# Sender rows kept in SBUF, attention rows scattered into a dense table, softmax on 80 partitions

## The diff under test

- `edge_messages` gathers the sender rows into one tile `x_rows` of 40 x 512 floats per partition, which stays in SBUF; the table `x_edges` is no longer stored, nor loaded by e1. In e1 the compact add and the normalisation work in place on `x_rows`.
- `node_mlp` stores its result twice, as `x2` and `x2_attended`.
- `edge_attend` adds the node's row of `x2` to its sums by an indirect DMA and scatters the last row of each node into `x2_attended`, in place of adding the bias and storing the compact table `attended`.
- e3 gathers from `x2_attended` and `node_conv1` loads it plainly; both add the bias `bo` on VectorE, and the indirect add of `attended` is gone from both.
- The softmax runs on 80 partitions (8 heads x 10 chunks of 512 positions). A first pair of scans gives each chunk's ends, TensorE turns them, short scans carry them between the chunks, and a second pair of scans starts from what was carried. The key comparisons and the split of `wo` are made during `edge_logits`, which no longer turns its logits.

```diff
     # edge_sums
             def add_sums(i, s):
+                if in_order:
+                    hold(pool, comp_ready, i * S + s + 1, held)
...
+                nc.gpsimd.indirect_dma_start(g.x_rows[:, i * S + s, :] if in_order else x[s][:, :], None, comp, bass.IndirectOffsetOnAxis(comp_idx[:, s:s + 1], 0),
                                              bounds_check=last_sum, compute_op=ALU.add).then_inc(got_c[s], 16)
-            skewed(pool, ET, ([] if in_order else [(0, gather)]) + ([(2, add_sums)] if normed else []), S)
+            skewed(pool, ET, ([] if in_order else [(0, gather)]) + ([(0, add_sums)] if in_order else []), S, peel=ET // S if in_order else 2)
...
+            def add_bias(i, s):
+                dve.wait_ge(got_x[s], i * 16 + 16)
...
+                nc.vector.tensor_tensor(x[s][:, :], x[s][:, :], bias_row[:, :], ALU.add).then_inc(biased, 1)
...
-            def load(i, s):
-                t = i * S + s
-                if later(i):
-                    sp.wait_ge(m_ready, t - S + 1)
-                sp.dma_start(x[s][:, :], rows[bass.ds(t * P, P), :]).then_inc(got_x[s], 16)
     # edge_logits: no turn_logits and keep_logits; in their place
+                nc.vector.scalar_tensor_tensor(g.logits[:, s, :, bass.ds(i, 1)].rearrange("p h c -> p (h c)"), dots[:, s, :], float(DK) ** -0.5,
...
     # edge_softmax
+            def both_ways(step, data, op0, op1, start, rows):
+                gate = g.gap if op0 == ALU.add else g.joined
+                nc.vector.tensor_tensor_scan(ahead[:, :], gate[:, 0:CHUNK], data, start, op0, op1)
+                nc.vector.tensor_tensor_scan(backwards(behind[:, :]), backwards(gate[:, 1:CHUNK + 1]), backwards(data),
+                                             start, op0, op1).then_inc(ends_ready, 1)
+                dve.wait_ge(ends_turned, step)
+                nc.vector.tensor_tensor_scan(before[:, 1:ROWS + 1], rows[:, 0, :], psE[:, 0, :], 0.0, op0, op1)
+                nc.vector.tensor_tensor_scan(backwards(after[:, 0:ROWS]), backwards(rows[:, 1, :]), backwards(psE[:, 1, :]),
+                                             0.0, op0, op1).then_inc(carry_ready, 1)
+                dve.wait_ge(carry_turned, step)
+                link(nc.vector.tensor_copy(carried[:, :], psC[:, :]))
+                nc.vector.tensor_tensor_scan(ahead[:, :], gate[:, 0:CHUNK], data, carried[:, 0:1], op0, op1)
+                link(nc.vector.tensor_tensor_scan(backwards(behind[:, :]), backwards(gate[:, 1:CHUNK + 1]), backwards(data),
+                                                  carried[:, 1:2], op0, op1))
...
     # edge_attend
-                nc.gpsimd.tensor_tensor(biased[s][:, :], sums[s][:, :], bias_row[:, :], ALU.add).then_inc(biased_ready, 1)
+            def add_x(i, s):
+                t = i * K + s
+                pool.wait_ge(emptied, t + 1)
+                nc.gpsimd.indirect_dma_start(sums[s][:, :], None, x, bass.IndirectOffsetOnAxis(g.src_row[:, 0, t:t + 1], 0),
+                                             bounds_check=last_row, compute_op=ALU.add).then_inc(added[s], 16)
+
+            def scatter(i, s):
+                t = i * K + s
+                pool.wait_ge(added[s], i * 16 + 16)
+                nc.gpsimd.indirect_dma_start(out, bass.IndirectOffsetOnAxis(g.end_row[:, t:t + 1], 0), sums[s][:, :], None,
+                                             bounds_check=last_row, oob_is_err=False).then_inc(stored[s], 16)
+
+            skewed(pool, ET, [(0, add_x), (2, scatter)], K, peel=ET // K)
...
-                    act.wait_ge(biased_ready, i * K + s - K + 1)
+                    act.wait_ge(stored[s], i * 16)
                 nc.scalar.activation(s_hi[s][:, :], ps[s][:, :], ACT.Copy).then_inc(s_high, 1)
     # node_mlp
+                for table in out:
+                    sp.dma_start(table[bass.ds(t * P, n), :], y[r][0:n, :]).then_inc(stored[r], 16)
     # node_conv1
-            def add_a(i, s):
-                pool.wait_ge(a_ready, i * S + s + 1)
-                hold(pool, got_x[s], i * 16 + 16, held)
-                nc.gpsimd.indirect_dma_start(xb[s][:, :], None, comp_a, bass.IndirectOffsetOnAxis(idx[:, 0, s:s + 1], 0),
-                                             bounds_check=last_sum, compute_op=ALU.add).then_inc(got_a[s], 16)
...
+            def add_bias(i, s):
+                dve.wait_ge(got_x[s], i * 16 + 16)
+                nc.vector.tensor_tensor(xb[s][:, :], xb[s][:, :], o_row[:, :], ALU.add).then_inc(biased, 1)
     # edge_messages
-            def store_x(i, s):
-                sp.wait_ge(got[s], i * 16 + 16)
-                sp.dma_start(x_edges[bass.ds((i * K + s) * P, P), :], x_in[s][:, :]).then_inc(x_stored[s], 16)
...
+                nc.gpsimd.indirect_dma_start(g.x_rows[:, t, :], None, x, bass.IndirectOffsetOnAxis(idx[:, s:s + 1], 0),
                                              bounds_check=last_row, oob_is_err=False).then_inc(got[s], 16)
```

More of the change, by code:

```diff
@@ L451, in split_weight, with edge_sums @@
     return (name, src.rearrange("(k p) n -> p k n", p=P), hi, lo)
-def edge_sums(nc, g, tag, rows, out, comp=None, comp_order=0, by_degree=False, normed=True, in_order=False, then=None):
+def edge_sums(nc, g, tag, rows, out, comp=None, comp_order=0, bias=None, by_degree=False, normed=True, in_order=False, then=None):
     S, B = 8, 4
@@ L465, in edge_sums @@
         sem = lambda n: nc.alloc_semaphore(f"{tag}_{n}")
-        x = [sb(f"x{s}", [P, D]) for s in range(S)]
+        x = [] if in_order else [sb(f"x{s}", [P, D]) for s in range(S)]
+        x_at = lambda i, s: g.x_rows[:, bass.ds(i * S + s, 1), :].rearrange("p a n -> p (a n)") if in_order else x[s][:, :]
         carry = [sb(f"carry{s}", [P, P]) for s in range(S)]
@@ L476, in edge_sums @@
         if normed:
-            lag = 8
+            lag = 6 if in_order else 8
             comp_idx = sb("comp_idx", [P, S], I32)
+            bias_row, bias_in, biased = sb("bias_row", [P, D]), sem("bias_in"), sem("biased")
             same = [sb(f"same{s}", [P, P]) for s in range(S)]
-            m = [sb(f"m{s}", [P, D]) for s in range(S)]
+            m = [] if in_order else [sb(f"m{s}", [P, D]) for s in range(S)]
             stats, mv = sb("stats", [P, S, 6]), sb("mv", [P, S, 2])
@@ L527, in stage @@
                                             0.0, None, ALU.add).then_inc(comp_ready, 1)
+            def add_bias(i, s):
+                dve.wait_ge(got_x[s], i * 16 + 16)
+                if isinstance(i, int) and i * S + s == 0:
+                    dve.wait_ge(bias_in, 16)
+                nc.vector.tensor_tensor(x[s][:, :], x[s][:, :], bias_row[:, :], ALU.add).then_inc(biased, 1)
             def measure(i, s):
                 t = i * S + s
-                dve.wait_ge(got_c[s], i * 16 + 16)
-                nc.vector.bn_stats(stats[:, s, :], x[s][:, :]).then_inc(measured, 1)
+                if bias is None:
+                    hold(dve, got_c[s], i * 16 + 16, held_dve)
+                else:
+                    dve.wait_ge(biased, t + 1)
+                nc.vector.bn_stats(stats[:, s, :], x_at(i, s)).then_inc(measured, 1)
             def aggregate(i, s):
@@ L575, in apply @@
                 t = i * S + s
-                act.wait_ge(coef_ready, t + 1)
-                if later(i):
-                    act.wait_ge(summed, t - S + 1)
-                nc.scalar.activation(m[s][:, :], x[s][:, :], ACT.Identity, bias=shift[:, s:s + 1],
+                if in_order:
+                    hold(act, coef_ready, t + 1, held_act)
+                else:
+                    act.wait_ge(coef_ready, t + 1)
+                    if later(i):
+                        act.wait_ge(summed, t - S + 1)
+                nc.scalar.activation(x_at(i, s) if in_order else m[s][:, :], x_at(i, s), ACT.Identity, bias=shift[:, s:s + 1],
                                      scale=(rdis if by_degree else rstd)[:, s:s + 1]).then_inc(m_ready, 1)
@@ L645, in load_weights @@
                     weights.load(sp)
-            skewed(sp, ET, ([(0, load)] if in_order else []) + [(0, load_weights), (lag, store)], S)
+            if bias is not None:
+                sp.dma_start(bias_row[:, :], bias_rows(bias)).then_inc(bias_in, 16)
+            skewed(sp, ET, [(0, load_weights), (lag, store)], S)
             for s in range(S):
@@ L654, with edge_logits @@
 DK = D // HEADS
-def edge_logits(nc, g, x, weights, biases, v_dram):
+CHUNK = 4 * P
+NCH = EPAD // CHUNK
+ROWS = HEADS * NCH
+def edge_logits(nc, g, x, weights, biases, v_dram, then):
     with ExitStack() as ctx:
@@ L665, in edge_logits @@
         w_parts = Weights(nc, ctx, split)
+        w_next = Weights(nc, ctx, then, w_parts.full[0:1])
         (_, _, wq_hi, wq_lo), (_, _, wk_hi, wk_lo), (_, _, wv_hi, wv_lo) = split
@@ L772, in step @@
                 last.then_inc(high, 1)
-                if exists(back(i, s, 3)[0]):
-                    keep_logits(*back(i, s, 3))
+                if isinstance(t, int) and t == K:
+                    w_next.highs(act)
```

(128 more changed lines are left out.)

170 lines of the change are left out of this document (59 added, 111 removed).

## What the kernel has to compute

```python
x = layernorm(x + messages(x, edges))        # segment sums over receivers
x = layernorm(x + mlp(x + segment_sum(x[src], dst)))
# attention: rows, cols = edge_index
logits = einsum('ehd,ehd->eh', q[rows] * scale, k[cols]) + att_bias     # 8 heads
p = exp(logits - segment_max(logits, rows)[rows])
att = p / segment_sum(p, rows)[rows]
x = layernorm(x + segment_sum(att * v[cols], rows) @ Wo + bo)
x = layernorm(x + conv2(relu(conv1(x, edges)), edges))
```

## Where the time went without the edit

| stage | from, to | length | PE | DVE | POOL | DMA share |
|---|---|---|---|---|---|---|
| edge_messages | 150 to 374 | 224 | 211.10 | 162.39 | 126.33 | 0.46 |
| e1 | 374 to 518 | 144 | 85.85 | 64.84 | 62.86 | 0.91 |
| node_mlp | 518 to 1081 | 563 | 487.43 | 422.65 | 356.81 | 0.69 |
| edge_logits | 1081 to 1474 | 393 | 370.82 | 204.53 | 80.75 | 0.29 |
| edge_softmax | 1474 to 1550 | 76 | 8.70 | 61.91 | 0.00 | 0.04 |
| edge_attend | 1550 to 1728 | 178 | 165.44 | 124.12 | 52.12 | 0.36 |
| e3 | 1728 to 1876 | 148 | 84.89 | 75.14 | 102.31 | 0.89 |
| node_conv1 | 1876 to 2264 | 388 | 285.68 | 204.43 | 244.63 | 1.05 |
| e4 | 2264 to 2350 | 86 | 60.71 | 48.16 | 42.40 | 0.78 |
| node_conv2 | 2350 to 2633 | 283 | 258.12 | 203.36 | 228.12 | 1.01 |

### Profiler output for the unedited kernel

How to read it: one execution, slowest core, us unless ns; L and a number is a source line. 1 busy time by engine, 2 the same in 40 slices (tenths; PEclk the granted TensorE clock), 3 DMA queues, 4 the chain that set the end, 5 groups by cost and what they waited for, 6 DMA issues and landing times. The chain is left out here.

```text
span 2632.9 us, 40562 instructions
## 1 busy us (share of the span) xinstructions
PE 2122.5 (81%) x10406; PEld 1713.3 (65%) x10406; DVE 1660.8 (63%) x4694; ACT 1155.6 (44%) x2341; POOL 1339.7 (51%) x1008
## 2 busy tenths in 40 slices
PE   6789967549999998699999349946388777669998
PEld 4667745437777777588888248834366655558877
DVE  5747744457888886455555767735355555447777
ACT  1456645426556564311111114435366666554444
POOL 1456634377777773222221003368476666358886
PEclk9889987869999998799999669979699999889999
DMA  1044459878787782422222013369899999689998
GB/s 34 12 142 155 150 160 237 213 151 174 159 177 157 163 179 61 176 86 88 85 88 68 28 56 128 126 168 249 198 271 284 279 285 279 192 291 281 319 319 257
DMA packets 249600, 455.82 MB, mean 173 GB/s; under 512 B 41347, under 2 KB 43725, under 8 KB 249244
## 3 DMA queue, kind: packets, MB, share of 16 engines
q0 software_dynamic: 88240, 177.74, 35.0%
q1 hardware_dynamic: 161260, 276.95, 30.1%
HBM read 297.08 MB, written 157.49 MB: 173 GB/s over the span
## 5 line engine op out<-in xcount | busy, mean ns | idle before, releaser
L619 PE MATMUL e_ps<-e_m,e_same 128*128 128x256 f32 x320 | 100.5, 443 | 124.9 <-DVE e_carry L548 119.6
L699 POOL DMA_INDIRECT el_xs<-x,el_idx x40 | 40.8, 1021 | 289.9 <-DVE el_idx L785 286.7
L957 POOL TENSOR_TENSOR ea_biased<-ea_sums,ea_bias_row 128x512 f32<-128x512 f32 x40 | 52.1, 1303 | 250.4 <-ACT ea_sums L1037 250.4
L771 ACT ACTIVATE el_xT_hi<-el_psT 128x512 fp32r<-128x512 f32 x80 | 43.5, 595 | 308.3 <-PE el_psT L745 308.3
L1208 POOL DMA_INDIRECT nm_u<-x_sums,nm_idx x79 | 127.0, 1607 | 95.8 <-issue 55.1
L1196 POOL DMA_INDIRECT nm_x<-messages,nm_idx x79 | 130.3, 1649 | 85.6 <-DMA nm_x<-in_x_dram 68.9
L1461 POOL DMA_INDIRECT n_x<-attended,n_idx x79 | 122.3, 1548 | 99.5 <-issue 38.1
L619 PEld LDWEIGHTS e_ps<-e_m,e_same 128*128 128x128 f32 x320 | 63.5, 213 | 155.8 <-DVE e_carry L548 126.2
L1637 POOL DMA_INDIRECT n_v<-conv_sums,n_idx x79 | 123.6, 1564 | 49.5 <-DMA n_v<-conv_hidden 25.4
L624 PE MATMUL e_ps<-e_sums,e_carry 128*128 128x256 f32 x468 | 133.0, 410 | 15.7 <-ACT e_sums L587 15.7
L1467 POOL DMA_INDIRECT n_v<-x_sums,n_idx x79 | 122.3, 1549 | 44.3 <-issue 13.7
(11 more groups left out here) (328 smaller groups left out, 7022.7 us busy)
## 6 DMA issues: line engine op xcount, KB each, us to landing
n_x<-x SPq DMA_DIRECT2D x156, 256.0 KB, 9.4
x_sums<-e_sums SPq DMA_DIRECT2D x80, 256.0 KB, 4.4
nm_x<-in_x_dram SPq DMA_DIRECT2D x78, 256.0 KB, 4.5
x<-nm_y SPq DMA_DIRECT2D x78, 256.0 KB, 8.5
x<-n_x SPq DMA_DIRECT2D x78, 256.0 KB, 10.8
conv_hidden<-n_gz SPq DMA_DIRECT2D x78, 256.0 KB, 11.3
n_v<-conv_hidden SPq DMA_DIRECT2D x78, 256.0 KB, 7.7
out_dram<-n_y SPq DMA_DIRECT2D x78, 256.0 KB, 7.5
```

The source lines that it names most:

```text
L619: last[c] = nc.tensor.matmul(ps[c][s % B][:, 0:HALF], same[s][:, :], part[:, half[c]], start=n == 0, stop=alone and part is parts[-1])
```

## Forecast, written ahead of the run

Transfers were taken to bind node_conv1, e1 and e3, and a VectorE chain the softmax. Terms -85, -30, -38, -50, -3, +12 and +8 summed to -186, so 2448 us, range 2405 to 2505.

## Measured

The edit saved 7.8% of the run time.

The changed kernel takes 2433.88 us (median of four runs, 2424.65 to 2448.56), against 2640.15 us for the kernel before beside it; the ratio is 0.9222, with a 95% interval of 0.915 to 0.9294. The profiled execution has a span of 2432.7 us, 200.2 us less than before. The busy times by stage of the changed kernel answer to the earlier trace rows; the columns are start:end, length, PE, PEld, DVE, ACT and POOL busy (instructions), granted clock, DMA share and GB/s.

The account below looks back on a forecast made before the run.

Parts of the forecast that it names:

- node_conv1: Stage said to wait for transfers, DMA engines busy 1.05, no engine near full; it loses one indirect add per tile: -85 us.
- The softmax: Chain on VectorE: scans shrink tenfold to about 1.1 us, eight needed, four TensorE exchanges; about 26 of 76 us stay: -50.
- An add: Indirect add in node_conv1, priced at about 1.5 us from DMA time per tile, 5.2 us before and 3.6 in node_conv2.
- The step that failed: Node_conv1 falls from 388 towards node_conv2's 283 us, but 79 VectorE bias adds, some 0.7 us each, eat part: -85.
- E3: Keeps gather and store, as e4, which takes 86 us, but also normalises: -30 us.
- E1: Loses the plain load, 0.7 of 3.2 us per tile, and the add's wait for it; about 105 us left: -38.
- Edge_attend: Needs an add, then a scatter, before one of four buffers comes free, near the limit of its four-tile cycle: +12 us.
- The second store in node_mlp: In node_mlp, the added second store of the result was put at +8 us.

Follow-up runs that it names:

- e4: Not a run: a stage of the kernel, in which GpSimd only gathers; it takes 86 us in the kernel before the change.

## Review

### Why the prediction was right

The kernel was forecast at 2448 us, in a range of 2405 to 2505, and took 2433.88 us. Nearly all of the gain is the sum of four stages, and each was right in sign and within 9 us; one of the four was right in size by luck.

**The main cause.** The kernel lost about 200 us: 85 in node_conv1, 54 in the softmax, 36 in e3 and 29 in e1. The largest part comes from the accumulate per node tile that node_conv1 no longer issues. In node_conv1 it was said that the stage waits for transfers (DMA share 1.05, no engine full) and that an indirect accumulate per tile would be gone. That is what happened. With an accumulate of as many rows put back into a spare tile that nothing reads, and whose landing held up no instruction in the trace, node_conv1 took 402.9 us in place of 302.7 (388 before the change), and e3 147.3 in place of 111.5 (148 before). So the accumulate cost its time by being there, not as a link in the chain of waits. A plain store of the same size, which takes nothing from GpSimd or VectorE, still lengthened node_conv1 by 37 us: the DMA engines pace it. A plain indirect gather of the same rows lengthened it by 73.5 us. By share and length the store added 46 us of DMA time, the gather 64 and the accumulate 118, so the stage's rise follows the DMA time in order; what part of the rise is GpSimd's turn was not separated. An add was priced at about 1.5 us of DMA time: from its queue's share and bytes it took 1.43 us before the change. The stage did not give all of it back: its DMA time fell from 1.05 x 388 = 407 us to 0.98 x 302.7 = 297 us, by 110, and its length by 85.

The Trainium skill's "DMA: Bandwidth & Descriptors", section "Issuing engines are not separate DMA queues", says that transfers issued by the scalar, the sync or the gpsimd engine run on the same 16 DMA engines and interleave. By that rule a transfer issued by SyncE slows a stage whose accumulates come from GpSimd, and the trace agrees, with the 37 us.

**The softmax**, said to keep 26 of 76 us because scans get ten times shorter and twice as many, kept 21.9. A scan took 1.2 us where it had taken 10.81, and carrying the chunk ends through TensorE 1.6 us, twice. Of the 54 us, the comparisons (8.4 us) and the split of wo (2.3 us) went into edge_logits, where VectorE has room; that stage went from 393 to 389 us. The rest came from the 80 partitions with their shorter rows: eight long scans took 9.9 us together where four had taken 43.2.

**The step that failed, with a right size.** The prediction took node_conv1 to fall to the 283 us of node_conv2, which moves as many transfers per tile, but for the bias adds on VectorE (0.7 us each), which would give back part: -85 in place of -105. With these adds left out node_conv1 takes 302.4 us, against 302.7 with them. So they give back nothing, and that -85 was met to within a microsecond is luck. The 20 us that separate the stage from node_conv2 are not VectorE's but for the most part the transfers': the DMA time is 0.98 x 302.7 = 297 us here and 1.00 x 283.2 = 283 us there. A plain tile takes 0.71 us of the DMA engines in both, an accumulate 1.59 us here and 1.46 there, which is 10 us over 79 tiles. Why it takes longer here stays open. Node_conv1 loads one table and stores two, node_conv2 loads two and stores one; whether that matters was not tried.

**E3 and e1.** E3 was put at -30 and gave 36.5. Here the bias add does count: with it left out the stage takes 90.8 us, 20.7 less. E3 went from waiting for transfers (share 0.89) to being paced by VectorE (91.8 of 111.5 us busy). E1 was put at -38 and gave 29.3: with a plain transfer per tile put back, on no chain, it takes 132.6 us, so the load's own traffic is worth some 18 us; the other 11 lie in the add's wait for the load or in the buffers, and were not separated. The forecast that the stage would come near 105 us was 10 us too good.

**What was added.** Edge_attend was put at +12, near the limit of its four buffers; it gave +5.3 in the profiled execution. The limit is real: the same code took 189.6 to 192.0 us in three variants that changed other stages, where ScalarE waited for the scatter for 52.3 us in one, against 7.4 us in the execution of 183.3. With eight buffers it does not wait for the scatter, and the stage takes 182.4 us. The remaining 4 to 5 us over the 178 before are the drain of the last add and scatter, 11 us from the last copy to the next stage where it was 4, less 3 us at the head, where the first product of VectorE starts 2.8 us into the stage in place of 5.6. The second store in node_mlp, put at 8 us, cost 3.3: the DMA share there rose from 0.69 to 0.77 and TensorE, busy for 487 of 566 us, still paces the stage.

### What to carry to other kernels

In a stage at a DMA share near 1, price a transfer by what it takes of all DMA engines, by its queue's share and bytes in that stage, and expect back most of what it took even if nothing waits for it: here 85 us of stage for 110 us of DMA time. A sparse table that many stages add by indirect accumulate can be worth scattering once into a dense copy: the extra store cost 3.3 us in a stage that TensorE paced. Then look which engine is next, since the same bias add was free in a stage still paced by transfers and cost 21 us in one that was not.

### What the runs showed of the hardware that was not expected

Per tile of 256 KB, an accumulating indirect transfer took 1.4 to 1.6 us of the 16 DMA engines, and a plain one 0.7 to 0.75. An indirect gather took 0.9 us in e4 of the changed kernel (9.49 MB in 46.1% of 70 us). Added to node_conv1 on no chain, a plain store cost 37 us, an indirect gather 73.5 and an accumulate 100, for 79 tiles of the same payload. The Trainium skill's "DMA: Bandwidth & Descriptors", section "SDMA does more than copy", lists an elementwise add among the small compute units inline with the data stream of each DMA engine. The unit itself does not show in a trace; a transfer with the add held the engines about twice as long as a plain one.

A stage at the edge of its buffer cycle showed two lengths for the same code, 183.3 us and 189.6 to 192.0 us, at a granted TensorE clock of 0.94 to 0.95 in all four; a single trace of such a stage is not enough to price a change there.

An add on GpSimd went with a slower VectorE. In edge_attend before the change, the VectorE operation on 128 x 128 elements that writes `ea_carry` took 1.37 us in 29 of its 40 turns, each time beside GpSimd's add of the bias, and 0.28 us in the other 11; after the change, where that add is gone, it took 0.28 us in all 40. One pair of rows from the kernel before:

```profile
1712.92 1.29 POOL L957 TENSOR_TENSOR ea_biased<-ea_sums,ea_bias_row 128x512 f32<-128x512 f32 x1 [2.78 <-ACT ea_sums L1037]
1712.92 1.37 DVE L1016 TENSOR_SCALAR ea_carry<-key_row,prev_last 128x128 fp32r<-128x128 f32 x1
```

After the change VectorE was busy for 95.24 us of the stage in place of 124.12, with 200 instructions in both. It saved no time there, since TensorE was busy for 165 to 166 of the stage's 178 to 183 us.
